# Order of the token tiles, place of two weight loads, and the engine that sums the feed-forward weights

### Which function is being tuned?

```python
xn = _layernorm(x)
x = x + attn(xn) + ffn(xn)

# attn: q through a 512-wide bottleneck; one key and value head; window of 512;
# compressed keys, 16 tokens each; sums of both outputs go through Wg and Wo
q = (h @ Wq_c @ Wq_up).reshape(b, t, H, D)
k_sw, v_sw = h @ Wk, h @ Wv
ck = rmsnorm(h.reshape(b, nb, M * HID) @ W_comp, k_norm_w)

# ffn: bitlinear(x, w) quantizes rows of x to 8 bits and w to -1, 0, 1
scale = jnp.clip(jnp.mean(jnp.abs(w)), EPS, None)
wq = jnp.clip(jnp.round(w / scale), -1.0, 1.0) * scale
h = bitlinear(x, w_gate_up); a, b = jnp.split(h, 2, axis=-1)
out = bitlinear(silu(a) * b, w_down)
```

### What was edited?

The own tiles come first (`TO`), then the four before them, then the oldest four; keys and values follow in that order (`KO`), and the query projections start after the fifth tile. The second piece of `wcomp` and `wqup` are loaded in the first block, into the space of buffers that have been used up there: `wcp1` in that of `xnf[0]` once the own tiles are done, `wqup` in that of the two token buffers once the last tile is normalised. VectorE does all 128 sums through three buffers (40, 10, 48 and 30 tiles in the four blocks), and ScalarE's sums and its queue's loads are gone.

```diff
-PPV = [0, 32, 40, 72, 88]
-PPA = [0, 32, 40, 72, 80]
-NPV = 2
+PPV = [0, 40, 50, 98, 128]
+NPV = 3
...
+    xt_b = _sb(xl, nc, "xt", [128, 2 * C], side="right")
+    xnf0 = _sb(xl, nc, "xnf0", [128, C], side="right")
+    wqup, wcp1 = xt_b[:].bitcast(BF16), xnf0[:].bitcast(BF16)
...
+    TO = list(range(8, 16)) + list(range(4, 8)) + list(range(4))
+    KO = list(range(4, 12)) + list(range(4))
...
         def _(g):
-            for i in range(NVT):
+            for n, i in enumerate(TO):
...
-                if i == 2:
                     g.dma_start(out=wkv[:], in_=dram["wkv"]).then_inc(s_wkv, 16)
-                if i == 6:
+                if n == 3:
                     g.dma_start(out=wqc[:], in_=dram["wqc"]).then_inc(s_wqc, 16)
-                if i == 12:
+                if n == 11:
                     g.dma_start(out=wcp0[:], in_=dram["wcomp"][:, 0:4096]
                                 ).then_inc(s_wcp[0], 16)
+            g.wait_ge(s_ki, QT)
+            g.wait_ge(s_cx, QT)
+            g.dma_start(out=wcp1, in_=dram["wcomp"][:, 4096:8192]).then_inc(s_wcp[1], 16)
+            g.wait_ge(s_nm, NVT)
+            g.dma_start(out=wqup, in_=dram["wqup"]).then_inc(s_wqup, 16)
...
-                if i > NOT:
-                    turn_k1(i - NOT - 1)
-                if i >= 5:
-                    keys_values(i - 5)
-                if i >= 13:
-                    queries(i - 13)
-            turn_k1(QT - 1)
-            queries(3)
-            keys_values(NKV - 1)
-            for k in range(4, 8):
-                queries(k)
+                if 1 <= n <= QT:
+                    turn_k1(n - 1)
+                if 1 <= n <= NKV:
+                    keys_values(n - 1)
+                if 5 <= n < 13:
+                    queries(n - 5)
...
-                for n in range(2):
+                for n in range(2 + i % 2):
                     pp_sum_v(v, tiles.pop(0))
...
         def _(g):
-            g.dma_start(out=wcp[1][:], in_=dram["wcomp"][:, 4096:8192]).then_inc(s_wcp[1], 16)
-            g.dma_start(out=wqup[:], in_=dram["wqup"]).then_inc(s_wqup, 16)
...
-                if u % 2:
+                if u >= 6:
                     pp_sum_v(v, tiles.pop(0))
...
                     scale_sw(h - 1, 1)
                     scale_sw(h - 1, 2)
+                pp_sum_v(v, tiles.pop(0))
+                if h:
                     combine(h - 1)
                 evict_c(h)
                 if h:
                     evict_out(h - 1)
-                for n in range(2):
-                    pp_sum_v(v, tiles.pop(0))
+                pp_sum_v(v, tiles.pop(0))
                 mask(h, 4, s_m4)
+                pp_sum_v(v, tiles.pop(0))
```

More of the change, by code:

```diff
@@ L121 @@
 NVA = 129
-PPV = [0, 32, 40, 72, 88]
-PPA = [0, 32, 40, 72, 80]
-NPV = 2
-NSUM = PPV[-1] + PPA[-1]
+PPV = [0, 40, 50, 98, 128]
+NPV = 3
+NSUM = PPV[-1]
 def build_nc():
@@ L189, in _program @@
     s_plv = [sem(f"s_plv{i}") for i in range(NPV)]
-    s_pla = sem("s_pla")
-    s_ppv, s_ppa = sem("s_ppv"), sem("s_ppa")
+    s_ppv = sem("s_ppv")
     pp_v = [_sb(ppes, nc, f"ppv{i}", [128, 2048]) for i in range(NPV)]
-    pp_a = _sb(ppes, nc, "ppa", [128, 2048])
     def pp_load_v(s, n):
@@ L204, in pp_sum_v @@
                      apply_absolute_value=True).then_inc(s_ppv, 1)
[L206 to L219, removed]
     s_idn, s_aux, s_iota = sem("s_idn"), sem("s_aux"), sem("s_iota")
@@ L244, in _program @@
     ph1 = es.enter_context(ExitStack())
-    xt = [_sb(ph1, nc, f"xt{i}", [128, C]) for i in range(2)]
+    xt = [xt_b[:, C * i:C * (i + 1)] for i in range(2)]
     xn_tm = [_sb(ph1, nc, f"xntm{i}", [128, C], BF16) for i in range(2)]
-    xnf = [_sb(ph1, nc, f"xnf{i}", [128, C]) for i in range(2)]
+    xnf = [xnf0, _sb(ph1, nc, "xnf1", [128, C])]
     k1i = _sb(ph1, nc, "k1i", [128, C], I16)
@@ L267, in _program @@
     k3, v3 = heads(k_f[:], NKV), heads(vaug[:], NKV)
-    NOT = NVT - QT
+    TO = list(range(8, 16)) + list(range(4, 8)) + list(range(4))
+    KO = list(range(4, 12)) + list(range(4))
     s_xt = [sem("s_xt0"), sem("s_xt1")]
@@ L289, in _ @@
         def _(g):
-            for i in range(NVT):
[L291 to L295, removed]
+            for n, i in enumerate(TO):
+                if n >= 2:
+                    g.wait_ge(s_nm, n - 1)
+                g.dma_start(out=xt[n % 2], in_=dram["x_tm"][128 * i:128 * (i + 1), :]
+                            ).then_inc(s_xt[n % 2], 16)
+                if n == 1:
                     g.iota(iot[:], [[1, 32]], base=0, channel_multiplier=0,
                            allow_small_or_imprecise_dtypes=True).then_inc(s_iota, 1)
-                if i == 2:
                     g.dma_start(out=wkv[:], in_=dram["wkv"]).then_inc(s_wkv, 16)
-                if i == 6:
+                if n == 3:
                     g.dma_start(out=wqc[:], in_=dram["wqc"]).then_inc(s_wqc, 16)
-                if i == 12:
+                if n == 11:
                     g.dma_start(out=wcp0[:], in_=dram["wcomp"][:, 0:4096]
                                 ).then_inc(s_wcp[0], 16)
+            g.wait_ge(s_ki, QT)
[3 more added lines that the diff above has]
+            g.dma_start(out=wqup, in_=dram["wqup"]).then_inc(s_wqup, 16)
         @block.tensor
@@ L313, in turn, with turn_x @@
                 mm.then_inc(done, 1)
-            def turn_x(i):
-                if i < NOT:
-                    t.wait_ge(s_nm, i + 1)
+            def turn_x(n):
+                if n < QT:
+                    t.wait_ge(s_cx, n + 1)
                 else:
-                    t.wait_ge(s_cx, i - NOT + 1)
+                    t.wait_ge(s_nm, n + 1)
                 for b in range(2):
-                    if i:
-                        t.wait_ge(s_ex, 2 * (i - 1) + b + 1)
-                    turn(xn_tm[i % 2], b, tp[b], s_tx)
+                    if n:
+                        t.wait_ge(s_ex, 2 * (n - 1) + b + 1)
+                    turn(xn_tm[n % 2], b, tp[b], s_tx)
             def turn_k1(j):
@@ L330, in turn_k1, with keys_values @@
                     turn(k1b, b, tp[2 + b], s_tk)
-            def keys_values(kt):
-                u = kt // 2
-                if kt == 0:
+            def keys_values(n):
+                m, kt = n // 2, KO[n]
+                if n == 0:
                     t.wait_ge(s_wkv, 16)
-                if kt % 2 == 0 and u >= 2:
-                    t.wait_ge(s_kve, 2 * (u - 1))
-                t.wait_ge(s_ex, 2 * (kt + 5))
+                if n % 2 == 0 and m >= 2:
+                    t.wait_ge(s_kve, 2 * (m - 1))
+                t.wait_ge(s_ex, 2 * (n + 1))
                 for c in range(NCH):
-                    mm = t.matmul(pkv[u % 2][:, 256 * (kt % 2):256 * (kt % 2 + 1)],
+                    mm = t.matmul(pkv[m % 2][:, 256 * (n % 2):256 * (n % 2 + 1)],
                                   xnT3[:, c, KV0 + 128 * kt:KV0 + 128 * (kt + 1)],
@@ L343, in keys_values @@
                                   start=c == 0, stop=c == NCH - 1)
-                if kt % 2:
+                if n % 2:
                     mm.then_inc(s_kvm, 1)
@@ L352, in queries @@
                     t.wait_ge(s_qce, k - 1)
-                t.wait_ge(s_ex, 2 * (NOT + 4 * (th + 1)))
+                t.wait_ge(s_ex, 8 * (th + 1))
                 for c in range(NCH):
@@ L361, in _ @@
             t.wait_ge(s_idn, 16)
-            for i in range(NVT):
-                turn_x(i)
-                if i == 2:
+            for n in range(NVT):
+                turn_x(n)
+                if n == 2:
                     t.wait_ge(s_cv, 1)
@@ L368, in _, with out_xn @@
                              stop=True).then_inc(s_ct, 1)
-                if i > NOT:
-                    turn_k1(i - NOT - 1)
-                if i >= 5:
-                    keys_values(i - 5)
-                if i >= 13:
-                    queries(i - 13)
-            turn_k1(QT - 1)
-            queries(3)
-            keys_values(NKV - 1)
-            for k in range(4, 8):
-                queries(k)
+                if 1 <= n <= QT:
[4 more added lines that the diff above has]
+                    queries(n - 5)
         @block.scalar
         def _(a):
-            def out_xn(i):
+            def out_xn(n):
+                i = TO[n]
                 for b in range(2):
-                    a.wait_ge(s_tx, 2 * i + b + 1)
+                    a.wait_ge(s_tx, 2 * n + b + 1)
                     a.copy(xnT3[:, 8 * b:8 * (b + 1), 128 * i:128 * (i + 1)],
@@ L400, in spill_k1, with out_kv @@
                             ).then_inc(s_k1s[j % 2], 16)
[L402 to L406, removed]
+            def out_kv(m):
+                kt = KO[2 * m]
+                a.wait_ge(s_kvm, m + 1)
+                src = pkv[m % 2][:].rearrange("p (k o d) -> p k o d", k=2, o=2)
+                a.copy(k3[:, kt:kt + 2, :], src[:, :, 0, :]).then_inc(s_kve, 1)
+                a.copy(v3[:, kt:kt + 2, 0:128], src[:, :, 1, :]).then_inc(s_kve, 1)
             def out_qc(k):
@@ L417, in deviation @@
```

(68 more changed lines are left out.)

### What did one profiled run look like?

One profiled execution on the slowest core, in us unless ns is written; L12 is line 12 of the kernel. 1 busy time (PEld: TensorE's weight loads), 2 busy tenths in 40 slices (PEclk: granted clock), 3 DMA queues, 4 the chain that ended last, 5 costly groups with the idle time before them and its releaser, 6 DMA issues. The chain is left out here.

```text
span 2430.5 us, 31876 instructions; the slowest of 8 cores (2410.4 to 2430.5 us)
## 1 busy us (share of the span) xinstructions
PE 1990.3 (82%) x11804; PEld 1094.6 (45%) x11804; DVE 1491.1 (61%) x1567; ACT 808.6 (33%) x1011; POOL 199.5 (8%) x312
## 2 busy tenths in 40 slices
PE   0134646397978899899999999999999767799997
PEld 0123423386867764444444444444444323344443
DVE  4677358565656534566676666766766767644552
ACT  2356525565656532123333333332111343000000
POOL 0000000000000000011101011010000022111110
PEclk9966877699989999999999999999999899899999
DMA  7999584789989978688888888887542497755451
GB/s 245 283 301 294 178 172 139 175 212 209 226 203 225 215 224 287 251 290 293 284 294 289 303 285 296 284 298 257 182 156 87 168 315 276 267 195 193 182 209 64
DMA packets 91738, 565.59 MB, mean 233 GB/s; under 512 B 10946, under 2 KB 11202, under 8 KB 34882
## 3 DMA queue, kind: packets, MB, share of 16 engines
q1 hardware_dynamic: 42514, 298.25, 34.8%
q0 software_dynamic: 42160, 219.17, 32.9%
q10 hardware_dynamic: 6912, 46.14, 5.6%
HBM read 575.06 MB, written 44.04 MB: 255 GB/s over the span
## 5 line engine op out<-in xcount | busy, mean ns | idle before, releaser
L1356 PE MATMUL pu<-k1r,wgut 128*128 128x512 bf16 x2048 | 452.5, 379 | 0.0
L1356 PE MATMUL pg<-k1r,wgut 128*128 128x512 bf16 x2048 | 452.5, 379 | 0.0
L1356 PEld LDWEIGHTS pu<-k1r,wgut 128*128 128x128 bf16 x2048 | 200.4, 98 | 241.7
L1356 PEld LDWEIGHTS pg<-k1r,wgut 128*128 128x128 bf16 x2048 | 200.3, 98 | 241.2
L915 PE MATMUL pw<-wob,wg_b 128*128 128x256 bf16 x2048 | 259.5, 283 | 52.2 <-DMA wg_b<-wgt 39.2
L203 DVE TENSOR_REDUCE ppcol<-ppv 128x1 f32<-128x2048 f32 x88 | 198.7, 2280 | 109.7 <-DMA ppv<-wgu 109.5
L915 PEld LDWEIGHTS pw<-wob,wg_b 128*128 128x128 bf16 x2048 | 201.5, 101 | 83.7 <-issue 56.1
L1534 PE MATMUL pd<-k,wdt 128*128 128x512 bf16 x960 | 211.2, 381 | 11.5 <-DVE hq L1606 11.5
L1372 ACT ACTIVATE gst<-hst 128x1024 f32<-128x1024 f32 x52 | 55.0, 1057 | 467.3 <-DVE hst L1428 467.3
L311 PE MATMUL tp<-identb,xntm 128*128 128x128 bf16 x256 | 30.5, 308 | 189.8 <-ACT xnT L386 105.2
L1391 DVE TENSOR_SCALAR wgut<-wgu_i 128x2048 bf16<-128x2048 int32 x128 | 157.0, 1227 | 23.2 <-DVE wgu_i L1386 22.8
(11 more groups left out here) (213 smaller groups left out, 2346.1 us busy)
## 6 DMA issues: line engine op xcount, KB each, us to landing
wguf<-wgu SPq DMA_DIRECT2D x128, 1024.0 KB, 7.3
ppv<-wgu SPq DMA_DIRECT2D x88, 1024.0 KB, 11.8
wdf<-wd POOLq DMA_DIRECT2D x64, 1024.0 KB, 9.2
wdf<-wd SPq DMA_DIRECT2D x64, 1024.0 KB, 7.8
ppa<-wgu ACTq DMA_DIRECT2D x40, 1024.0 KB, 8.4
wob<-wo POOLq DMA_DIRECT2D x32, 1024.0 KB, 12.2
h_spill<-hst POOLq DMA_DIRECT2D x52, 512.0 KB, 4.7
hq<-h_spill POOLq DMA_DIRECT2D x52, 512.0 KB, 7.0
```

The source lines that it names most:

```text
L1356: mm = t.matmul(heads(bank[:, 512 * th:512 * (th + 1)], 4), wgu_t[k % NWT][:, 128 * c:128 * (c + 1)], k1r4[:, 4 * th:4 * (th + 1), c, :], ...
```

### How fast was the old version?

| what | value |
|---|---|
| time, median of 3 runs | 2444.29 us (2441.7 to 2446.79) |
| the profiled execution: its time, its span on the slowest core | 2432.02 us, 2430.5 us |
| busy share of the span | TensorE 82%, VectorE 61%, ScalarE 33% |
| moved | 565.59 MB, mean 233 GB/s |
| first and second block | 0 to 293 us, 293 to about 443 us |
| third and fourth block | to about 890 us, to about 997 us |

### What happened to the run time?

Faster: a run takes 1.4% less time than it did.

The changed kernel took 2411.14 us (median of 4 runs, 2408.23 to 2414.42) where the kernel before took 2444.41: a ratio of 0.9859, 95% interval 0.9844 to 0.9875. Repeated later beside other kernels it came to 0.9862 (0.9834 to 0.9891). The profiled execution took 2409.77 us, with a span of 2408.2 on its slowest core, core 6. The spans of the two traces differ by 22 us and the times by 33, since the traced execution of before (2432.02 us) lay 12 us under that kernel's median.

A forecast was written before the change was run, and what follows sets the result against it. The first stage was taken as bound by transfers, the second by VectorE, with TensorE waiting for weights in the third and the feed-forward part untouched. -66 + 5 + 0 + 20 = -41 us gave 2403 us, range 2376 to 2430.

The forecast's parts named there:

- The first step: First stage to first query matmul: from 322.3 to near 256 us, with the projection tail gone as well, -66 us.
- the last normalisation, forecast at 235 us: End of the first stage: last token tile normalised at about 235 us instead of 254.4, with 66 MB read instead of 72.
- 3.5 us per MB: First stage, bound by transfers: rate from about 72 MB read until 254.4 us before the change, applied to 66 MB after.
- open whether the DMA engines would stay as full: First stage: open whether two queues, without ScalarE's, keep the DMA engines as full as the 90 to 96% before.
- 8 MB counted as weights: First stage, before the change: 8 MB of weights within the about 72 MB read; 10 MB within the 66 after.
- The way from there to the query matmul: From last normalisation, about 235 us, to first query matmul, near 256: loading wqup, taken as 4 MB, needs some 15 to 20 us.
- Two more sums in the second block, +5 us.: Second stage, bound by VectorE: two more sums of 2.28 us each give +5 us.
- One more sum per head in the third block costs 0.: Third stage: the extra sum fits VectorE's 2.96 us idle before the combine, and TensorE waits for weights, so 0.
- The fourth block grows by 20 us.: Fourth stage: 30 sum tiles instead of 20, 33 us at 317 GB/s, 13 us of it free in VectorE's idle time: +20 us.
- The forecast other side: About 2475 us: first stage only 30 us shorter, every head delayed (+36 us), fourth stage +25 us; chance of slower 0.06.

### Why was the prediction right, and where its sum was off?

The prediction was 2403 us, 41 us under the kernel before; it became 2411, 33 us under. The main cause is the order of the tiles. With the order alone changed, and sums and loads as before, the kernel took 0.9895 of the time (0.9869 to 0.992), about 26 of the 33 us (1.05% of 2444). In the kernel before, the own tiles came last, and TensorE's projections of the queries stood behind the last normalised tile: the second block began 40 us after it (252.3 and 292.0 us, medians of the eight cores). With own tiles first it began 13 us after it (250.7 and 263.9). The order and the early loads together, with the old sums, gave 0.9862 (0.9826 to 0.9898), as much as the whole change (0.9859, 0.9844 to 0.9875).

- **The total is nearer than its terms.** The first step, down to the first query matmul, was forecast 18 to 20 us too good, the second and fourth blocks about 5 and 8 to 10 us too dear, and the third, put at 0, took 4 to 9 us more. That these errors nearly cancel is luck. By the medians of the cores the feed-forward part begins 22 and 30 us earlier in the two traces of the changed kernel; the first is less than the 33 us between the median times because the traced execution of before was a short one (12 us under its median).
- **"The first query matmul moves from 322 to 256 us, -66 us."** This is the step that was mis-sized: it moved by 46 and 48 us in two traces (318.1 to 272.6 and 270.0). The order brought 26 of them, the move of the sums 12, the early loads 7 to 10 (read from kernels with one part more each: 318.1, 292.0, 279.6, 272.6 and 270.0 us). What failed is the last normalisation, forecast at 235 us: it came at 249.4 and 247.7. The prediction took 3.5 us per MB over from before, so that 8 MB of sums fewer should be worth 28 us. They brought 12 us where the order was changed and the loads left in the second block (250.7 to 238.4), and 16 where only the sums were moved (252.3 to 236.0). The two kernels with the new order that kept ScalarE's sums moved a MB in 3.5 us (250.7 us for 72 MB, 258.3 for 73). The kernels without them took 3.7 (236.0 and 238.4 us for 64) to 3.8 (249.4 and 247.7 for 65). The prediction had named it as open whether the DMA engines would stay as full.
- **Sizes that were wrong and did little harm.** Of the 8 MB counted as weights, 4 are weights and 4 are quantized tiles that are written (not all of them by then in the kernel before); `wcp1` is 1 MB, not 2, and `wqup` 2 MB, not 4. The early `wcp1` cost 6 to 7 us before the last normalisation, near the 7 that 2 MB at 3.5 us would. The way from there to the query matmul was forecast at 21 us and took 23 and 22: `wqup` landed 17 and 16 us after its issue, inside the 15 to 20 that had been put for twice the bytes. Issued together with `wcp1` at the start of the second block, the same 2 MB took 26 to 30 us.
- **What set the rate.** With two buffers for the sums instead of three the last tile came at 277.7 us for 65 MB, 4.3 us per MB, and the DMA engines were only 58% busy from 200 to 250 us where they had been 91%. So the number of buffers, and with it the reads that can be under way, bears on the rate. The page "DMA: Bandwidth & Descriptors" of the Trainium skill (section "Issuing engines are not separate DMA queues") says that transfers of all queues share 16 engines and that a further queue only saves issue time; by that, the loss of ScalarE's queue alone would cost next to nothing. No run here took away that queue alone: its buffer, freed by a second engine, went with it, and VectorE, which now frees all buffers, had 8 sums more to do there. Which of them made 3.5 into 3.7 stays open.
- **The early loads.** They were meant to end a wait of 27 us for `wqup`. The query matmul waits no longer, but part of the wait moved to the end of the first block: on all 16 cores of two traces the second block's first ScalarE activation started 2.4 to 2.5 us after `wqup` had landed, and 6 to 12 us after VectorE's last sum. With the loads put back in the second block (and the sums moved) it started 1.5 to 1.6 us after the last sum. So 7 to 10 us were won of the 27. The times do not separate them surely: 0.9899 (0.9859 to 0.9938) with late loads against 0.9859 and 0.9862 with early ones, and with the old sums 0.9895 (0.9869 to 0.992) against 0.9862 (0.9826 to 0.9898).
- **"Two more sums in the second block, +5 us."** The block took 121.6 and 121.4 us from its first query matmul where it had taken 121.0: the two sums are hardly seen. They were not tried by themselves.
- **"One more sum per head in the third block costs 0."** It was small. In the changed kernel the block took 449.9 and 444.6 us where it had taken 440.8. With three sums per head on VectorE the block took 442.9 to 449.9 us in five traces, with two 440.8 to 446.4 in three, so how much of the 4 to 9 us is the third sum's is not shown; 16 sums of 2.28 us would be 36.
- **"The fourth block grows by 20 us."** It grew by 12 and 10 (117.8 to 129.3 and 127.6), by 9 with the sums moved alone, and not at all where the old shares stayed (117.4 and 116.4). On the traced cores the last sum slipped by 30.6 us within the block (from 94.3 to 124.9 us after its start), near the 33 foreseen. But 17.6 us of that were free, not 13: the way from the last sum to the feed-forward part fell from 23.8 to 6.2 us, as VectorE no longer waits at the change of blocks either (5.63 to 0.32 us).
- **The sums' move as a whole** brought 12 to 19 us at the first query matmul and gave back about 10 in the fourth block. Alone it was worth 0.2% (0.9977, 0.9958 to 0.9997); on top of the rest no gain of it was seen.

The forecast other side, 2475 us, wanted a first block only 30 us shorter, 36 us more in the third block and 25 in the fourth. The first query matmul came 46 to 48 us earlier, the third block grew by 4 to 9 us and the fourth by 10 to 12.

### What carries over to other kernels?

When a block ends with one engine's work behind the last of a stream of tiles, put first the tiles that need that work most: here the order alone was worth 1%, and it needs no byte less. A load fetched early is paid by whatever is being read then, and a block may wait for it at its end: of a wait of 27 us, 7 to 10 us were won. When buffers are merged or an engine is freed, take the rate of the transfers as a term of its own: it changed from 3.5 to 3.7 or 3.8 us per MB with three buffers behind one engine, and to 4.3 with two.

### What did the runs show of the hardware?

- One buffer of 1 MB more or less for the same sums changed the first block by 28 to 30 us and the fourth by 22 to 24: from 900 to 950 us the DMA engines were 75% busy at 252 GB/s with two, and 100% busy at 328 GB/s with three.
- The first block's end waited for a load that GpSimd had issued, though only the second block uses it. In the two traces of the changed kernel, on all 16 cores, the second block's first ScalarE activation started 2.4 to 2.5 us after `wqup` had landed, while VectorE's last sum had ended 6 to 12 us before it. On the core shown the last sum ended at 266.5 us, wqup (issued at 255.5, 17.6 us to land) landed at 273.1, and TensorE's first matmul of the next block stood at 274.4. With two buffers for the sums, where wqup landed about 3 us before the last sum ended, the activation came 1.5 to 1.6 us after that sum, as it did with the sums moved and the load put into the next block. What waits at the block's end is not shown.
